# Five GRU steps on a graph: the adjT product of a lane as twelve 512-column matmuls in place of twenty-four of 256

## Chip, cores, metric

One Trainium2 chip, 8 cores, each with two of the 16 batch elements. There is no traffic between cores. The metric is the device time of the slowest core, in microseconds, median of several runs.

## What is computed

`x` is 16 x 512 nodes x 128 features, `adj` 512 x 512. Four residual layers follow each other, each closed by a layer norm. The first is the one that matters here, five steps of a gated unit whose two neighbour sums use the same matrix:

```
for step in range(5):                      # layer 0
    m  = adj @ h                           # m_in = m_out
    av = concat([m, m])
    u3 = h @ u3_w.T + u3_b
    z  = sigmoid(av @ w3_w.T + w3_b + u3)
    r  = sigmoid(av @ w4_w.T + w4_b + u3)
    v  = tanh(av @ w5_w.T + w5_b + (r * h) @ u5_w.T + u5_b)
    h  = (1 - z) * h + z * v
x = layernorm(x + h)
x = layernorm(x + relu(chebyshev(x, adj) @ Theta1 + bias))      # layer 1
x = layernorm(x + attention(x) @ v)                             # layer 2, tanh-capped scores
x = layernorm(x + sum_k T_k(laplacian(adj)) x Ws[k] + bias)     # layer 3
```

## The kernel before

A batch element is a *lane* (`k`, two on a core) and each lane's 512 nodes are cut into two *halves*; a half of a lane is a *unit* (`u` = 0, 1 for lane 0 and 2, 3 for lane 1). Features stand on the 128 partitions, nodes along the free axis. Every unit owns two PSUM banks, `bank0[u]` and `bank1[u]`, each wide enough for 512 fp32 columns; most operations use 256 of them.

Precision comes from a split: a matrix is kept as a rounded part `_hi` (float32r) and a rest `_lo`, and a product is made of three matmuls, hi x hi, hi x lo and lo x hi. So every tensor that PE reads is made twice: ACT copies the rounded part (`m_hi`, `n_hi`, `q_hi`, `t_hi`) and DVE or POOL subtracts to get the rest (`m_lo`, ...).

The work is a list of stages, `STAGES`. A GRU step is A (the product with adjT: `A hi0`, `A lo0`, `A hi1`, `A last`, 12 matmuls of a unit, lines 666, 667 and 673), R (`R u3`, `R w4`, `R w5`, then `r_tanh`, `rh`, `q_hi`, `q_lo`), U (`U w34`, `U u5`, `z_tanh`, `v_tanh`, `h_kept`, `v_taken`, `h_new`) and T (`T turn`, two transposes back to nodes on partitions, then `n_hi`, `n_lo`, `t_hi`, `t_lo`). The first step's product is A0, whose matmuls come in the order in which adjT's four blocks arrive (lines 656 to 660). The last step's T is TL, which goes on with layer 1's norm (`norm summed`, `stats`, `moments`, `var_eps`, `rstd`, `normed`) and `X turn`; then come XA (product with adj), Y, Z and so on.

In A, unit u computes m for its own 256 nodes from all 512 nodes of its lane, so it reads n_hi and n_lo of both halves as weights and `adjT[:, c, own]` as the moving side, and writes 256 columns of `bank1[u]`:

```
def mix_hi(h, mat_hi, mat_lo, start):
    wait("n_hi", k * HALVES + h)
    for c in range(h * HC, (h + 1) * HC):
        pe.matmul(b1, n_hi[k][:, c, :], mat_hi[:, c, own], start=start and c == 0, stop=False)
        pe.matmul(b1, n_hi[k][:, c, :], mat_lo[:, c, own], start=False, stop=False)
```

The two units of a lane load the same n_hi and n_lo as weights, each for itself. `A m_hi` of a unit (ACT) waits for `bank1` of that unit, `A m_lo` (DVE) for its m_hi, `R w4 hi` (PE) for m_hi, `R w4 lo` and `R w5` for m_lo.

The order of instructions on each engine is fixed when the program is built: `timetable()` plays the graph of `OPS` against the table `PLAN`, which has for each operation, stage and unit the time at which it is due; the engines then run their lists in order and wait on semaphores. In the names below, `A hi0 of unit 2` is one such entry. The helper `low` records all subtractions as line 1021 and `copy` all copies as line 865, so tiles tell them apart. The loads from HBM are issued by SP in one row at the start.

Of the kernel before, what the change touches and what calls it, by code (L numbers as in the profile page):

```python
# [1236 lines left out]
```

## Time and profile before

| | us |
|---|---|
| median of 3 runs | 141.42 (141.12 to 141.84) |
| the profiled execution, its own time | 141.21 |
| its span, first to last instruction, slowest core (4) | 139.5 |
| spans of the 8 cores | 138.5 to 139.5 |
| busy: PE, DVE, ACT, POOL | 132.5, 102.5, 90.8, 53.7 |
| last PE matmul group (turn) to end of span | 133.7 to 139.5 |

All rows are of core 4. PE's records are 0.28 us for a 256-column matmul although they are issued closer than that, so they overlap; the distance from one start to the next is the time that one takes. In a merged row (x2, x4) the duration runs from the first start to the last end. DVE and ACT also start the next operation before the record of the last has ended. GRU steps fill the time from about 6 to 81 us.

### The profile page before, as it was taken

The numbers are of one execution on the slowest core, as the hardware profiler recorded it, in microseconds if no ns is written. First come the engines' busy times: TensorE is split into PE (matmuls) and PEld (weight loads), VectorE is DVE, ScalarE is ACT, GpSimd is POOL, SyncE is SP. The second block draws the span as 40 slices with busy tenths as digits, with TensorE's granted clock in tenths as the row PEclk, the third lists the DMA queues.
The fourth block names the chain that finished last, engine by engine and source line by source line (L and its number), as shares of the span: only waits on it lengthen the run. The fifth ranks groups of instructions, "written<-read, shape, count | busy, mean of one in ns | idle before, by whom it ended". The sixth has DMA issues, their size and how long they took to land.

```text
span 139.5 us, 3018 instructions; the slowest of 8 cores (138.5 to 139.5 us)
## 1 busy us (share of the span) xinstructions
PE 132.5 (95%) x1072; PEld 129.8 (93%) x1072; DVE 102.5 (73%) x332; ACT 90.8 (65%) x234; POOL 53.7 (38%) x73
## 2 busy tenths in 40 slices
PE   6989999999999999999999999999999999999950
PEld 6879999999999999999999899999999999999930
DVE  0478888699997869587999987384987985612673
ACT  3767799977686789999967833534697475324220
POOL 1000009969542279999324406320110261420241
PEclk9999999999999999999999999999999999999995
DMA  4999500000000510000000000000000000000112
GB/s 127 199 289 276 223 1 5 0 5 0 0 0 5 50 25 0 7 0 0 2 0 5 2 0 0 5 0 0 0 2 5 0 0 5 0 0 0 42 38 75
DMA packets 2991, 4.86 MB, mean 35 GB/s; under 512 B 544, under 2 KB 1312, under 8 KB 2976
## 3 DMA queue, kind: packets, MB, share of 16 engines
q1 hardware_dynamic: 2976, 4.66, 12.4%
q8 instruction: 9, 0.15, 0.5%
q14 instruction: 6, 0.05, 0.1%
HBM read 4.13 MB, written 0.53 MB: 33 GB/s over the span
## 4 chain that ended last, share of the span: by engine, by line
PE 82%; DVE 7%; DMA 4%; ACT 2%; issue 1%; SPq 1%; POOLq 1%; POOL 0%; DVEq 0%
PE bank L666 10%; PE bank L667 10%; PE bank L673 10%; PE bank L650 6%; PE bank L645 6%; PE bank L646 6%; PE bank L640 6%; PE bank L815 5%; DMA At_f<-adjT 4%; PE bank L727 4%; PE bank L762 3%; PE bank L761 3%; PE bank L767 2%; PE bank L803 1%; PE bank L656 1%; PE bank L659 1%
## 5 line engine op out<-in xcount | busy, mean ns | idle before, releaser
L1187 POOL TENSOR_TENSOR rstd<-rstd,neg_half 128x2 f32<-128x2 f32 x16 | 11.2, 699 | 40.0 <-DVE rstd L1092 40.0
L1183 POOL TENSOR_TENSOR t_lo<-hT,t_hi 128x256 fp32r<-128x256 f32 x16 | 11.8, 738 | 31.3 <-ACT t_hi L865 31.3
L666 PE MATMUL bank<-adjT_hi,n_hi 128*128 128x256 f32 x64 | 16.7, 286 | 0.0
L667 PE MATMUL bank<-adjT_lo,n_hi 128*128 128x256 f32 x64 | 16.5, 282 | 0.0
L865 ACT ACTIVATE n_hi<-bank 128x256 fp32r<-128x256 f32 x24 | 9.4, 390 | 8.7 <-PE bank L762 7.8
L673 PE MATMUL bank<-adjT_hi,n_lo 128*128 128x256 f32 x64 | 12.2, 287 | 0.0
L1021 DVE TENSOR_TENSOR n_lo<-bank,n_hi 128x256 fp32r<-128x256 f32 x24 | 10.1, 420 | 2.9 <-ACT n_hi L865 2.6
L666 PEld LDWEIGHTS bank<-adjT_hi,n_hi 128*128 128x128 f32 x64 | 12.1, 189 | 0.1
L667 PEld LDWEIGHTS bank<-adjT_lo,n_hi 128*128 128x128 f32 x64 | 12.2, 190 | 0.0
L645 PE MATMUL bank<-m_hi,w_hi 128*128 128x256 f32 x40 | 11.6, 293 | 0.0
L1021 DVE TENSOR_TENSOR q_lo<-bank,q_hi 128x256 fp32r<-128x256 f32 x24 | 10.1, 419 | 2.0 <-ACT q_hi L865 1.3
L640 PE MATMUL bank<-ident,hT 128*128 128x128 f32 x56 | 10.8, 274 | 0.3 <-ACT hT L914 0.3
L646 PE MATMUL bank<-m_hi,w_lo 128*128 128x256 f32 x40 | 11.1, 281 | 0.0
L650 PE MATMUL bank<-m_lo,w_hi 128*128 128x256 f32 x40 | 11.0, 289 | 0.0
L891 ACT ACTIVATE bank<-bank,bias 128x256 f32<-128x256 f32 x20 | 9.1, 457 | 2.3 <-PE bank L727 2.1
L865 ACT ACTIVATE q_hi<-bank 128x256 fp32r<-128x256 f32 x24 | 9.3, 386 | 2.1 <-DVE bank L1041 1.7
L895 ACT ACTIVATE v_buf<-bank,bias 128x256 f32<-128x256 f32 x20 | 9.4, 484 | 1.5 <-PE bank L650 1.5
L1021 DVE TENSOR_TENSOR m_lo<-bank,m_hi 128x256 fp32r<-128x256 f32 x20 | 8.2, 419 | 2.6 <-ACT m_hi L865 2.6
L884 ACT ACTIVATE bank<-bank,bias 128x256 f32<-128x256 f32 x20 | 9.1, 455 | 1.5 <-PE bank L650 1.2
L1041 DVE SCALAR_TENSOR_TENSOR bank<-bank,hT 128x256 f32<-128x256 f32 x20 | 8.6, 428 | 1.6 <-ACT bank L884 1.3
L673 PEld LDWEIGHTS bank<-adjT_hi,n_lo 128*128 128x128 f32 x64 | 9.5, 189 | 0.0
L1053 DVE SCALAR_TENSOR_TENSOR bank<-bank,v_buf 128x256 f32<-128x256 f32 x20 | 8.6, 431 | 1.0 <-ACT v_buf L895 0.5
(155 smaller groups left out, 481.0 us busy)
## 6 DMA issues: line engine op xcount, KB each, us to landing
At_f<-adjT SPq DMA_DIRECT2D x4, 256.0 KB, 6.3
A_f<-adj SPq DMA_DIRECT2D x1, 1024.0 KB, 10.9
late_raw<-late_w SPq DMA_DIRECT2D x1, 576.0 KB, 11.5
x_in<-x SPq DMA_DIRECT2D x2, 256.0 KB, 4.8
out<-x_nat SPq DMA_DIRECT2D x4, 128.0 KB, 1.7
w_raw<-w_w SPq DMA_DIRECT2D x1, 384.0 KB, 7.7
dinv_row<-dinv_scratch SPq DMA_DIRECT2D x1, 256.0 KB, 4.9
u_raw<-u_w SPq DMA_DIRECT2D x1, 128.0 KB, 6.6
```

The lines of the kernel that those rows point to most:

```text
L640: mm = pe.transpose(bank0[u][:, c * P:(c + 1) * P], src(c), ident[:])
L645: pe.matmul(dst, w_hi[:, w, :], mv_hi, start=start, stop=False)
L646: pe.matmul(dst, w_lo[:, w, :], mv_hi, start=False, stop=False)
L650: return pe.matmul(dst, w_hi[:, w, :], mv_lo, start=False, stop=stop)
L666: pe.matmul(b1, n_hi[k][:, c, :], mat_hi[:, c, own], start=start and c == 0, stop=False)
L667: pe.matmul(b1, n_hi[k][:, c, :], mat_lo[:, c, own], start=False, stop=False)
L673: mm = pe.matmul(b1, n_lo[k][:, c, :], mat_hi[:, c, own], start=False, stop=c == C - 1)
L865: act.activation(dst, src, ACT.Copy).then_inc(sig[signal][u], 1)
L895: act.activation(v_buf[u][:], b1, ACT.Tanh, bias=bias[:, BV:BV + 1]).then_inc(sig["v_tanh"][u], 1)
L1021: dve.tensor_tensor(dst, src, hi.bitcast(F32), ALU.subtract).then_inc(sig[signal][u], 1)
L1183: pool.tensor_tensor(t_lo[k][:, own], hT[u][:], t_hi[k][:, own].bitcast(F32), ALU.subtract)\
L1187: pool.tensor_tensor(rstd[u][:, 1, :], rstd[u][:, 0, :], neg_half[:, 0:HC], ALU.pow)\
```

## The change

The kinds A0 and A are made once for a lane, with 512 columns, into the whole of `bank1` of the lane's first unit (0 or 2). The graph has one such node for each lane, and a signal of its own, `mixed`. ACT then makes two m_hi from the halves of that bank, one for each unit. Each m_lo waits for both m_hi of the lane, because it reads the bank that the other m_hi reads. `R w5`, which is the first to write `bank1` of its unit again, waits for both m_lo. `T turn` follows the lane's one `A last`. `t_f` becomes a tensor of the lane, and Z x waits for both m_copied. XA and Z stay at 256 columns: the kinds XAW and ZW of `WIDE_KINDS` stand in no stage. `PLAN` is new in all stages, and so is the order on every engine.

```
-PASS, TURN = 120, 165
+PASS, WIDE, TURN = 120, 217, 155
 MIXED_SPLIT = [
-    ("A m_hi", "act", COPY, "m_hi", "bank1"),
-    ("A m_lo", "dve", ELEM, "m_lo", "m_hi"),
+    ("A m_hi", "act", COPY, "m_hi", "mixed"),
+    ("A m_lo", "dve", ELEM, "m_lo", "m_hi@0 m_hi@1"),
 ]
-    "A": [("A hi0", "pe", 4 * PASS, None, "n_hi@0 v_tanh"),
-          ("A lo0", "pe", 2 * PASS, None, "=A_hi0 n_lo@0"),
-          ("A hi1", "pe", 4 * PASS, None, "=A_hi0 n_hi@1"),
-          ("A last", "pe", 2 * PASS, "bank1", "=A_lo0 =A_hi1 n_lo@1")] + MIXED_SPLIT,
+    "A": [("A hi0", "pe", 4 * WIDE, None, "n_hi@0 v_tanh"),
+          ("A lo0", "pe", 2 * WIDE, None, "=A_hi0 n_lo@0"),
+          ("A hi1", "pe", 4 * WIDE, None, "=A_hi0 n_hi@1"),
+          ("A last", "pe", 2 * WIDE, "mixed", "=A_lo0 =A_hi1 n_lo@1")] + MIXED_SPLIT,
-          ("R w5", "pe", W, None, "m_hi m_lo"),
+          ("R w5", "pe", W, None, "m_hi m_lo@0 m_lo@1"),
-    "T": [("T turn", "pe", TURN, "bank0", "=A_last@p h_new"),
+    "T": [("T turn", "pe", TURN, "bank0", "=A_last h_new"),
+WIDE_KINDS = ("A0", "A", "XAW", "ZW")
 PLAN = {
-    "A hi0": { 5: (20925, 21570, 26655, 27735), 9: (32985, 34785, 40995, 40515), 13: (46965, 47445, 54540, 53775),
...
# pe
+                wide = kind in WIDE_KINDS
+                mixed, nodes_out = (bank1[u][:], slice(0, N)) if wide else (b1, own)
+                both = (k * HALVES, k * HALVES + 1)
                     for c in range(h * HC, (h + 1) * HC):
-                        pe.matmul(b1, n_hi[k][:, c, :], mat_hi[:, c, own], start=start and c == 0, stop=False)
-                        pe.matmul(b1, n_hi[k][:, c, :], mat_lo[:, c, own], start=False, stop=False)
+                        pe.matmul(mixed, n_hi[k][:, c, :], mat_hi[:, c, nodes_out], start=start and c == 0, stop=False)
+                        pe.matmul(mixed, n_hi[k][:, c, :], mat_lo[:, c, nodes_out], start=False, stop=False)
                 if op == "R w5":
-                    wait("m_lo")
+                    for unit in both:
+                        wait("m_lo", unit)
                 if op == "Z x":
-                    wait("t_copied")
-                    wait("m_copied")
+                    for unit in both:
+                        wait("m_copied", unit)
+                    for unit in both if wide else (u,):
+                        wait("t_copied", unit)
# act
+                mixed = bank1[k * HALVES][:, own] if wide else b1
                 if op == "A m_hi":
-                    wait("bank1")
-                    copy("m_hi", m_hi[u][:], b1)
+                    wait_mixed()
+                    copy("m_hi", m_hi[u][:], mixed)
# dve
                 if op == "A m_lo":
-                    wait("m_hi")
-                    low("m_lo", m_lo[u][:], b1, m_hi[u][:])
+                    for unit in (k * HALVES, k * HALVES + 1):
+                        dve.wait_ge(sig["m_hi"][unit], at.now("m_hi"))
+                    low("m_lo", m_lo[u][:], bank1[k * HALVES][:, own], m_hi[u][:])
```

How it moves instructions is seen at three places. In the rows `bank_0` stands for either bank of unit 0, and so on.

First, DVE in the start-up, from the second lane's n_lo (x_in) to the split of the w weights. Before:

```order
L1025 SCALAR_TENSOR_TENSOR n_lo<-x_in,n_hi 128x256 x2
L1021 TENSOR_TENSOR m_lo<-bank_0,m_hi 128x256
L1021 TENSOR_TENSOR t_lo<-hT,t_hi 128x256
L950 TENSOR_TENSOR w_sum<-w_raw 128x384
L953 TENSOR_TENSOR w_sum<-w_sum 128x128
L1021 TENSOR_TENSOR t_lo<-hT,t_hi 128x256
```

Of the changed kernel, from the second t_lo on:

```order
L1042 TENSOR_TENSOR t_lo<-hT,t_hi 128x256
L978 SCALAR_TENSOR_TENSOR w_lo<-w_sum,w_hi 128x384
L1042 TENSOR_TENSOR m_lo<-bank_0,m_hi 128x256 x2
L1042 TENSOR_TENSOR m_lo<-bank_2,m_hi 128x256 x2
L988 TENSOR_TENSOR w_lo<-bank_3,w_hi 128x128
```

Unit 0's m_lo stood ahead of w_sum; all four m_lo, two a lane, now stand behind w_lo.

Second, PE in the last GRU step of lane 1, from `R w5` of unit 2 (m_hi, m_hi, m_lo of bank_2) to the first `U u5` (q_hi). Before:

```order
L645 MATMUL bank_2<-m_hi,w_hi 128x256
L646 MATMUL bank_2<-m_hi,w_lo 128x256
L650 MATMUL bank_2<-m_lo,w_hi 128x256
L666 MATMUL bank_0<-adj_hi,n_hi 128x256
L667 MATMUL bank_0<-adj_lo,n_hi 128x256
L666 MATMUL bank_0<-adj_hi,n_hi 128x256
L667 MATMUL bank_0<-adj_lo,n_hi 128x256
L673 MATMUL bank_0<-adj_hi,n_lo 128x256 x2
L645 MATMUL bank_3<-q_hi,w_hi 128x256
L646 MATMUL bank_3<-q_hi,w_lo 128x256
```

Of the changed kernel, from the two `R w4 lo`:

```order
L658 MATMUL bank_2<-m_lo,w_hi 128x256
L658 MATMUL bank_3<-m_lo,w_hi 128x256
L653 MATMUL bank_2<-m_hi,w_hi 128x256
L654 MATMUL bank_2<-m_hi,w_lo 128x256
L658 MATMUL bank_2<-m_lo,w_hi 128x256
L653 MATMUL bank_3<-m_hi,w_hi 128x256
L654 MATMUL bank_3<-m_hi,w_lo 128x256
L658 MATMUL bank_3<-m_lo,w_hi 128x256
L653 MATMUL bank_2<-q_hi,w_hi 128x256
L654 MATMUL bank_2<-q_hi,w_lo 128x256
L658 MATMUL bank_2<-q_lo,w_hi 128x256
```

The six matmuls of `XA hi0` and `XA lo0` (adj_hi, adj_lo) that stood between R and U of lane 1 have gone to a later place.

Third, DVE at the same place: lane 1's m_lo, lane 0's norm (x_nat, stats, moments, rstd) and lane 1's rh (bank_2<-bank_2,hT). Before:

```order
L1021 TENSOR_TENSOR m_lo<-bank_2,m_hi 128x256
L1075 SCALAR_TENSOR_TENSOR x_nat<-bank_1,x_in 128x256
L1041 SCALAR_TENSOR_TENSOR bank_3<-bank_3,hT 128x256
L1083 BN_STATS stats<-x_nat 128x6 x2
L1088 BN_AGGR moments<-stats 128x2 x2
L1041 SCALAR_TENSOR_TENSOR bank_2<-bank_2,hT 128x256
L1092 TENSOR_SCALAR rstd<-moments 128x2
L1021 TENSOR_TENSOR q_lo<-bank_3,q_hi 128x256
```

Of the changed kernel:

```order
L1097 SCALAR_TENSOR_TENSOR x_nat<-bank_0,x_in 128x256
L1105 BN_STATS stats<-x_nat 128x6 x2
L1042 TENSOR_TENSOR m_lo<-bank_2,m_hi 128x256 x2
L1097 SCALAR_TENSOR_TENSOR x_nat<-bank_1,x_in 128x256
L1110 BN_AGGR moments<-stats 128x2 x2
L1105 BN_STATS stats<-x_nat 128x6 x2
L1063 SCALAR_TENSOR_TENSOR bank_2<-bank_2,hT 128x256
L1114 TENSOR_SCALAR rstd<-moments 128x2
L1110 BN_AGGR moments<-stats 128x2 x2
L1063 SCALAR_TENSOR_TENSOR bank_3<-bank_3,hT 128x256
L1042 TENSOR_TENSOR q_lo<-bank_2,q_hi 128x256
```

Both m_lo of lane 1 are now neighbours, and unit 0's norm sum and stats stand ahead of them; unit 1's stand ahead of rh of unit 2.

## Rows read from the trace of the kernel before

**Rows 1.** the page: busy us, granted clock in slices, last chain by engine

```profile
PE 132.5 (95%) x1072; PEld 129.8 (93%) x1072; DVE 102.5 (73%) x332; ACT 90.8 (65%) x234; POOL 53.7 (38%) x73
...
PEclk9999999999999999999999999999999999999995
...
PE 82%; DVE 7%; DMA 4%; ACT 2%; issue 1%; SPq 1%; POOLq 1%; POOL 0%; DVEq 0%
```

**Rows 2.** cores: median span and granted clock of a die

```profile
die 1 (median of its cores): 139.0 us, clock 0.993
```

**Rows 3.** windows: us, then busy (x count) PE, PEld, DVE, ACT, POOL, clock, DMA

```profile
6.00:12.00 6.00, 5.27 (x37) 4.72 (x37) 4.59 (x11) 4.34 (x13) 0.00 (x0) 1.00 0.93 261
30.00:40.00 10.00, 10.00 (x86) 10.00 (x86) 9.37 (x28) 7.59 (x20) 7.51 (x11) 1.00 0.00 0
70.00:80.00 10.00, 9.94 (x83) 9.60 (x83) 9.49 (x35) 6.95 (x20) 3.60 (x5) 1.00 0.01 2
```

**Rows 4.** timeline of PE: start us, recorded us, engine and line

```profile
40.28 0.38 PE L640 MATMUL bank<-ident,hT 128*128 128x128 f32 x2
...
40.62 0.27 PE L645 MATMUL bank<-m_hi,w_hi 128*128 128x256 f32 x1
...
41.33 0.28 PE L666 MATMUL bank<-adjT_hi,n_hi 128*128 128x256 f32 x1
...
42.28 0.40 PE L673 MATMUL bank<-adjT_hi,n_lo 128*128 128x256 f32 x2
```

**Rows 5.** timeline of PE, 76.7 to 77.9 us

```profile
76.76 0.40 PE L673 MATMUL bank<-adj_hi,n_lo 128*128 128x256 f32 x2
...
77.88 0.28 PE L727 MATMUL bank<-m_hi,w_hi 128*128 128x256 f32 x1
```

**Rows 6.** timeline of all engines, 75.0 to 77.3 us

```profile
75.05 0.42 DVE L1021 TENSOR_TENSOR m_lo<-bank,m_hi 128x256 fp32r<-128x256 f32 x1
...
75.39 0.41 DVE L1075 SCALAR_TENSOR_TENSOR x_nat<-bank,x_in 128x256 f32<-128x256 f32 x1
...
75.73 0.36 PE L650 MATMUL bank<-m_lo,w_hi 128*128 128x256 f32 x1
...
76.05 0.47 DVE L1083 BATCH_NORM_STATS2 stats<-x_nat 128x6 f32<-128x128 f32 x2
...
76.29 0.44 ACT L884 ACTIVATE bank<-bank,bias 128x256 f32<-128x256 f32 x1
...
76.77 0.43 DVE L1041 SCALAR_TENSOR_TENSOR bank<-bank,hT 128x256 f32<-128x256 f32 x1
...
77.24 0.38 ACT L865 ACTIVATE q_hi<-bank 128x256 fp32r<-128x256 f32 x1 [0.20 <-DVE bank L1041]
```

**Rows 7.** timeline of PE, 118.9 to 119.9 us

```profile
118.98 1.03 PE L767 MATMUL bank<-t_f,late_sum 128*128 128x256 f32 x4
119.84 0.38 PE L761 MATMUL bank<-late_raw,t_f 128*128 128x128 f32 x2
```

**Rows 8.** timeline of DVE in the start-up

```profile
11.84 0.42 DVE L1021 TENSOR_TENSOR m_lo<-bank,m_hi 128x256 fp32r<-128x256 f32 x1 [0.16 <-ACT m_hi L865]
...
12.80 0.55 DVE L950 TENSOR_TENSOR w_sum<-w_raw 128x384 f32<-128x384 f32 x1
...
14.32 0.55 DVE L957 SCALAR_TENSOR_TENSOR w_lo<-w_sum,w_hi 128x384 fp32r<-128x384 f32 x1
```

**Rows 9.** tile w_raw: issue and landing of its load

```profile
L594 SPq DMA_DIRECT2D w_raw<-w_w x1: 433/433/433, 4.1 to 4.1; - x1
...
DMA to landing us min/median/max: 7.7/7.7/7.7
```

**Rows 10.** timeline of PE, the second step's first product

```profile
21.49 0.36 PE L666 MATMUL bank<-adjT_hi,n_hi 128*128 128x256 f32 x1
```

**Rows 11.** timeline of PE and ACT, 22.05 to 22.85 us

```profile
22.05 0.38 PE L640 MATMUL bank<-ident,hT 128*128 128x128 f32 x2
...
22.46 0.39 ACT L865 ACTIVATE n_hi<-bank 128x256 fp32r<-128x256 f32 x1
```

More of the change, by code:

```diff
@@ L125 @@
           ("Y n_lo", "dve", ELEM, "n_lo", "n_hi")],
-    "Z": [("Z x", "pe", 400, None, "t_copied m_copied"),
+    "Z": [("Z x", "pe", 400, None, "t_copied m_copied@0 m_copied@1"),
           ("Z hi0", "pe", 4 * PASS, None, "=Z_x n_hi@0"),
@@ L196 @@
 QK_UNIT = UNITS - 1
-FIRST_XA = {layer: j for layer in (1, 3) for j, stage in enumerate(STAGES) if stage == ("XA", layer)}
+FIRST_XA = {layer: j for j, (kind, layer) in enumerate(STAGES) if kind in ("XA", "XAW")}
 for layer, lo in [(1, "adj lo"), (3, "lap lo")]:
@@ L315 @@
-    24: (89734, 87016, 95548, 97313), 28: (105417, 107319, 112370, 117149), }, "norm var_eps": {
-    20: (72274, 75863, 82101, 81974), 24: (90985, 88267, 96799, 99676), 28: (107959, 109468, 113926, 118705),
-    32: (129902, 126558, 133219, 132360), },
[80 rows of a table added]
+    23: (80334, 80734, 89306, 89861), 31: (115469, 116936, 127129, 125198), }, "norm moments": {
+    20: (72686, 73626, 79729, 80391), 24: (87350, 89725, 97217, 99946), 28: (104234, 108104, 112801, 118638),
+    32: (125010, 127954, 131651, 130792), }, "norm n_hi": { 20: (75371, 76658, 81992, 83734),
@@ new lines @@
+    28: (106726, 110389, 114838, 120780), }, "norm n_lo": { 20: (76170, 77135, 82484, 84211),
+    28: (107203, 110866, 115315, 121257), }, "norm normed": { 20: (74516, 75708, 81352, 83094),
+    24: (88701, 91209, 98449, 101803), 28: (106086, 109544, 114033, 120140), 32: (126242, 129186, 133216, 132024), },
+    "norm rstd": { 20: (73781, 74978, 80489, 81814), 24: (87852, 90479, 97719, 100448),
+    28: (105209, 108814, 113303, 119140), 32: (125512, 128456, 132486, 131294), }, "norm stats": {
@@ L321 @@
-    "adjT hi": (5442, 6900, 7700, 8900,), "adjT lo": (6114, 7572, 8372, 9572,), "biases": (13385,),
-    "degree": (28275, 31940, 34215, 35380,), "diagonal": (27020, 31220, 33300, 34660,), "dinv": (40072,),
-    "dinv row": (40172,), "keep warm": (4630, 7204,), "lap diagonal": (51782, 54672, 57562, 61082,),
-    "lap hi": (54408, 56995, 60656, 63601,), "lap lo": (59752, 61722, 64452, 65842,),
-    "lap rows": (50172, 52422, 55312, 58202,), "lap scaled": (53440, 56121, 59475, 62727,), "negative": (42083,),
[3 rows of a table removed]
+    "adj hi": (22992, 24083, 24910, 25958,), "adj lo": (24200, 26980, 29760, 32540,),
@@ new lines @@
+    "adjT hi": (5970, 6900, 7700, 8900,), "adjT lo": (6642, 7572, 8372, 9572,), "biases": (13050,),
+    "degree": (27229, 29820, 34232, 36172,), "diagonal": (26320, 29100, 31880, 34660,), "dinv": (40672,),
+    "dinv row": (40772,), "keep warm": (4610, 8143,), "lap diagonal": (52414, 54664, 57554, 60444,),
+    "lap hi": (54786, 56632, 60864, 63238,), "lap lo": (61084, 63114, 64504, 66534,),
+    "lap rows": (50804, 53054, 55304, 58194,), "lap scaled": (53341, 55664, 59683, 61648,), "negative": (40899,),
[3 rows of a table added]
@@ L329 @@
 }
-BEGINS = [0] + [STAGES.index(stage) for stage in (("XA", 1), ("G", 2), ("XA", 3))]
+BEGINS = [0] + [j for j, (kind, _) in enumerate(STAGES) if kind in ("XA", "XAW", "G")]
 LAYER = [max(layer for layer, at in enumerate(BEGINS) if at <= j) for j in range(len(STAGES))]
@@ L341, with of_lane @@
         GIVEN[-1][op[3]] = GIVEN[-1].get(op[3], 0) + 1
+def of_lane(i):
+    (_, engine, *_), j = LIST[i]
+    return engine == "pe" and STAGES[j][0] in WIDE_KINDS
 def name_of(key):
@@ L402, in graph @@
                 assert not what.startswith("=")
-        for u in range(UNITS):
+        for u in range(0, UNITS, HALVES if of_lane(i) else 1):
             lane, h = divmod(u, HALVES)
             unit = {"": u, "0": lane * HALVES, "1": lane * HALVES + 1, "p": lane * HALVES + 1 - h}
-            nodes[u, i] = (engine, us, [(unit[whose], b) for b, whose in follows]
+            nodes[u, i] = (engine, us, [(lane * HALVES if of_lane(b) else unit[whose], b) for b, whose in follows]
                            + [n for n in SHARED_FOR.get((name, j), []) if n[0] != "qk lo" or u == QK_UNIT])
@@ L672, in mix_lo @@
                     for c in range(h * HC, (h + 1) * HC):
-                        mm = pe.matmul(b1, n_lo[k][:, c, :], mat_hi[:, c, own], start=False, stop=c == C - 1)
+                        mm = pe.matmul(mixed, n_lo[k][:, c, :], mat_hi[:, c, nodes_out], start=False, stop=c == C - 1)
                     if h == HALVES - 1:
-                        mm.then_inc(sig["bank1"][u], 1)
+                        mm.then_inc(sig["mixed" if wide else "bank1"][u], 1)
                 t_own = t_hi[k][:, own], t_lo[k][:, own]
@@ L760, in emit @@
                         s = slice(c * P, (c + 1) * P)
-                        pe.matmul(bank0[u][:, s], t_f[u][:, s], x_weights[1], start=True, stop=False)
+                        t_nodes = t_f[k][:, own.start + c * P:own.start + (c + 1) * P]
+                        pe.matmul(bank0[u][:, s], t_nodes, x_weights[1], start=True, stop=False)
                         mm = pe.matmul(bank0[u][:, s], m_f[u][:, s], x_weights[2], start=False, stop=True)
@@ L859, in emit, with wait_mixed @@
                 pair = bank0[u][:].rearrange("p (c n) -> p c n", c=HC)
+                wide = kind in WIDE_KINDS
+                mixed = bank1[k * HALVES][:, own] if wide else b1
                 def wait(signal):
                     act.wait_ge(sig[signal][u], at.now(signal))
+                def wait_mixed():
+                    if wide:
+                        act.wait_ge(sig["mixed"][k * HALVES], at.now("mixed"))
+                    else:
+                        wait("bank1")
                 def copy(signal, dst, src):
@@ L909, in emit @@
                     wait("bank0")
-                    copy("t_copied", t_f[u][:], b0)
+                    copy("t_copied", t_f[k][:, own], b0)
                 if op == "Z hT":
-                    wait("bank1")
+                    wait_mixed()
                     b = B_REL if layer == 1 else B_OUT
-                    act.activation(hT[u][:], b1, ACT.Relu if layer == 1 else ACT.Identity, bias=cols[:, b:b + 1])\
+                    act.activation(hT[u][:], mixed, ACT.Relu if layer == 1 else ACT.Identity, bias=cols[:, b:b + 1])\
                         .then_inc(sig["hT_copied"][u], 1)
@@ L929, in emit @@
                 if op == "XA m":
-                    wait("bank1")
-                    copy("m_copied", m_f[u][:], b1)
+                    wait_mixed()
+                    copy("m_copied", m_f[u][:], mixed)
             schedule(order["act"], emit, shared)
```

51 lines of the change are left out of this document (23 added, 28 removed), and 167 rows, old and new, of tables (PLAN, SHARED_PLAN).

## The prediction

> **What bounds the kernel now.** I read the page first, then clocks and spans of the cores, the windows, and last the timeline, because PE's busy figure can't be trusted here. The page says PE 132.5 us of 139.5, and PE is 82% of the chain that ended last; the granted clock stays at the upper level, 2.4 GHz, from start to tail [rows 1], and the cores agree [rows 2]. The windows show PE at 10.00 of 10.00 us in the GRU [rows 3]. But a 256-column matmul is recorded as 0.28 us while the next starts 0.12 us after it, so a wait of up to 0.16 us hides inside "busy". What counts is start to start. In the adjT product at 41.33 us eight matmuls start before the ninth at 42.28: 0.95 us, **0.119 us each** [rows 4]. The windows say it too: 86 starts in 10 us, transposes included, are 0.116 each [rows 3]. So for most of the run PE issues back to back, and the time is start-up, plus PE's slots, plus the few places where a slot comes late, plus the tail.
>
> PE is not alone: DVE works 9.37 us of 10 between 30 and 40 us, and 9.49 between 70 and 80 [rows 3]. That second stretch has one of the late places, where the last GRU step meets the layer norm. From 76.76 to 77.88 us PE issues five matmuls, R's and U's last with two of XA; five slots are 0.60 us, so 0.53 is lost [rows 5]. Behind it stands one chain: R w4 lo of unit 2 is issued at 75.73, its r_tanh starts on ACT at 76.29, rh on DVE at 76.77 (it stood behind lane 0's stats), q_hi on ACT at 77.24 [rows 6]. The wait is in DVE's queue, not in PE.
>
> **The change, part by part.**
>
> *1. Half the matmuls, twice as wide.* A lane's product was 24 matmuls of 256 columns and becomes 12 of 512. In the four steps of kind A that is 4 x 2 x 12 = 96 pairs. A pair costs 2 x 0.119 = 0.238 us. No row has a 512-column matmul. Lower bound: 512 columns at 2.4 GHz, 0.213. Upper bound: the pair itself, 0.238. The nearest row is L767, fp32 on both sides, whose four instructions start at 118.98 with the next line at 119.84: 0.215 us each, each with a weight load of its own [rows 7]. Another reading is "columns plus what 256 of them have on top": 0.119 - 0.107 = 0.012, giving 0.225. I take 0.216, since L767 is a spacing that was measured, at twice the narrow one's length, with the load hidden. Saved: 96 x 0.022 = **2.1 us** (at 0.238 nothing, at 0.225 1.2, at 0.213 2.4).
>
> The Trainium skill has a rule against this term: by "TensorE: Matmul & The Clock Gate", section "Back-to-back issue gap", the isolated warm gap is the columns over 2.4 GHz plus 2.5 ns. By it a pair would cost 0.218 us and one of 512 columns 0.216, and the change would be worth 96 x 0.0026 = 0.25 us. The trace disagrees at 256 columns (0.119 measured, 0.109 by the rule) and agrees on L767's 0.215.
>
> *2. The first step (A0).* Lane 0's 12 pairs run while adjT's blocks still arrive (PE is busy 5.27 us of the 6 from 6 to 12 us [rows 3]), so they give nothing. Lane 1's 12 run on a busy PE: 12 x 0.022 = 0.26. The order changes as well. Unit 0's m_lo stood on DVE at 11.84 us, ahead of w_sum at 12.80; now both m_lo of lane 0 stand behind w_lo, which starts at 14.32 today [rows 8]. I walked the new order. The w weights have landed at 4.1 + 7.7 = 11.8 us [rows 9], so without m_lo ahead of it w_sum can start some 0.5 us sooner, and w_lo is done near 14.4. PE comes to R w4 hi at about 15.3, later than now because it has finished lane 1's whole product by then, and doesn't wait; m_lo of unit 0 is ready at 15.05. Going on in the same way, the first A hi0, now at 21.49 us [rows 10], starts at about 21.77, but with U w34 and U u5 of unit 3 (six slots, 0.71 us) already behind it. So 21.49 + 0.71 - 21.77 = **0.43 us saved** (bounds 0 and 0.8: a walk over sixty entries can be off by that).
>
> *3. Both halves end together.* Before, unit 0's m_hi and m_lo were made while PE worked on unit 1's half. Now ACT gets two m_hi at once, and each m_lo waits for both m_hi. Say the product's last matmul is issued at s. Its record should be 0.28 + 0.11 = 0.39 us; m_hi takes 0.38 to 0.39 (as q_hi in the row), the second starting 0.26 later; m_lo takes 0.42 and its slot is 75.39 - 75.05 = 0.34 [rows 6]. So the second m_lo is there at about s + 1.9, against 1.2 for a unit alone. In the middle of the GRU the order has enough between. The tightest place is A hi0 of unit 0, which needs n_hi: from the turn's issue at 22.05 to n_hi's end at 22.85 is 0.80 us [rows 11]; the least that stands between in the new order is the turn (0.22: two transposes and a matmul take 0.34 from 40.28 to 40.62 [rows 4]) and five slots, 0.82. I allow **-0.2 us** for the whole middle (bounds 0 and -1.0).
>
> *4. The last step, lane 1.* This place gets worse. Before, six XA matmuls of lane 0 stood between R w5 of unit 2 and unit 3's U u5. Now R w5 of both units is followed directly by U u5 of unit 2, and all of XA comes later; on DVE, unit 0's norm sum and stats stand ahead of both m_lo. From s, with the durations of [rows 6]: unit 0's turn ends at s + 0.6; norm sum 0.65; stats 1.1 to 1.6 (a record of 0.47); m_lo of unit 2 at 1.6, of unit 3 at 1.94, done at 2.36; R w4 lo 2.04 and 2.38; R w5 until 3.2. Unit 2's r_tanh runs from 2.36 to 2.81, but rh waits on DVE behind unit 1's norm sum, unit 0's moments and unit 1's stats until 3.3; q_hi is 3.75 to 4.14. U u5 hi starts at 4.16, where PE without any wait would be at 2.81: 1.35 lost. U u5 lo waits for q_lo, which stands behind unit 3's rh, 0.32 more; X turn and U w34 of unit 3 about 0.2. In all 1.9 us against 0.53 now: **-1.35 us** (bounds -0.4, if DVE finds its norm work early, and -2).
>
> *5. The rest.* Y, Z, G, S and the second XA have the same matmuls in an order dealt anew: 0, +-0.3. Z x's wait for the other unit's m_copied costs nothing: that product ended at least one unit's product (1.4 us) earlier. The tail after 133.7 us is one unit's norm and store, unchanged.
>
> Sum: 2.1 + 0.43 - 0.2 - 1.35 = 1.0 us, from the profiled execution's own 141.21 (span 139.5, 1.7 around it). That run is 0.2 under the median, 141.42, so on the median **140.4 us**, -0.7%.
>
> **Rivals.** A measurement of this kernel can tell about 0.5% from no change, 0.7 us: faster is under 140.7, slower over 142.1.
> A. The forecast, 139.6 to 140.7: 0.45.
> B. The last step's extra loss doesn't come, nor the middle's: DVE's norm work there isn't larger than before, only paired. 2.1 + 0.43 = 2.5: 138.9. Against it: the place is late already, with six fillers in it [rows 5]. 0.17.
> C. The wide matmul costs 0.225: 1.2 in place of 2.1, sum 0.1: 141.3, no change. For it: the narrow one's 0.012 over its columns. 0.22. The Trainium skill's gap rule gives nearly the same by the other way, a pair that was already cheap: 0.25 + 0.43 - 1.55, 142.3; the narrow row speaks against it, and its chance is 0.01 within C.
> D. Slower, by one mechanism: at each of the eight wide products of kind A, PE waits for the second m_lo, 0.7 us later than for a unit alone. It decides from 0.27 us a product on, where it eats term 1; at 0.5 it costs 4.0, and with the sum of 1.0 the time is 144.4. For it: DVE at 9.37 of 10. Against it: a lane's whole R or U stands between. 0.11.
> E. The clock. With 0.213 of 0.216 us streaming the array is denser than at 0.107 of 0.119. At the lower level, 1.2 GHz, each us of PE's work takes two: five us there give 145.4. Against it: 1.00 in every window of [rows 3] with eight cores at work. 0.05. The Trainium skill names a drop of this kind (same page, Part 1, the peak-current limiter: three cores of a die in dense matmuls take the die to 13/16); this trace of eight cores shows none.
>
> **Numbers.** Faster: A 0.43, B 0.17, 0.05 of C: 0.65. Slower: D and nearly all of E, 0.15. Same: the rest of C and of A, 0.20. The range leaves out D and E and little below B: 138.8 to 141.7. The likeliest case alone is 139.6 to 140.7.
>
> **What would show it.** Step 1: the 512-column lines start 0.216 us apart; 0.225 or more is C. Step 2: the first A hi0 near 21.8 us, unit 3's U before it. Step 3: between narrow matmuls in the middle no distance over 0.2 except behind a turn, where 0.20 is ordinary. Step 4: in the last step PE late by some 1.4 us ahead of U u5 hi of unit 2, near 75 us, with DVE working through. The forecast is wrong if that hole is small (B), if holes of 0.3 us follow every product (D), or if the clock's row falls (E).

## The result and the profile after

The kernel after takes **143.07 us** (median of 7 runs, 142.16 to 143.67) against 141.42: the ratio is 1.0112, 95% interval 1.0081 to 1.0144. It is 1.1% slower, where 0.7% faster was forecast, and above the range's upper end of 141.7. The profiled execution took 143.07 as well; its longest core spans 141.4 us, against 139.5. One more execution of the kernel before took 143.81 us; it counts as disturbed (the slower of the chip's two states), and is in neither the median nor the ratio.

The page of the kernel after, lines that answer to [rows 1] (the third is the last chain by engine):

```profile
PE 133.2 (94%) x952; PEld 124.5 (88%) x952; DVE 100.8 (71%) x332; ACT 90.4 (64%) x234; POOL 54.0 (38%) x73
...
PEclk9999999999999999999999999999999999999998
...
PE 85%; DVE 7%; ACT 3%; issue 1%; POOLq 1%; POOL 0%; DVEq 0%; ACTq 0%
```

120 fewer PE records, 0.7 us more "busy": busy time still says nothing here. Spans and clocks of cores, which answer to [rows 2], say more:

```profile
core 0: 140.0 us, clock 0.999
...
core 4: 141.3 us, clock 0.997
core 5: 141.4 us, clock 0.997
core 6: 140.1 us, clock 0.997
core 7: 141.3 us, clock 0.996
```

Five cores are near 140.0 and three at 141.3 and more. So there are two questions: why the typical core is 1.1 us longer (the median core of a run spans 140.15 in the median run; before, 139.05), and why a few are 1.3 beyond that. The kernel waits for the slowest. In six of the seven runs the longest core spans 141.2 to 141.9 us and the time is 142.96 to 143.67; in the seventh no core is over 140.4, and it is 142.16.

**The wide matmul.** PE's timeline on core 0, columns as in [rows 4]:

```profile
37.76 0.40 PE L674 MATMUL bank<-adjT_hi,n_hi 128*128 128x512 f32 x1
38.00 0.40 PE L675 MATMUL bank<-adjT_lo,n_hi 128*128 128x512 f32 x1
38.23 0.39 PE L674 MATMUL bank<-adjT_hi,n_hi 128*128 128x512 f32 x1
38.46 0.40 PE L675 MATMUL bank<-adjT_lo,n_hi 128*128 128x512 f32 x1
38.69 0.29 PE L658 MATMUL bank<-t_lo,w_hi 128*128 128x256 f32 x1
```

Four start in 0.93 us, **0.232 each**, and that is the median between 22.5 and 74 us on every core too (some 88 a core, distances under 0.26 us). The forecast had 0.216. The pair costs 0.238 [rows 4]; 96 pairs give 0.6 us, not 2.1. The Trainium skill ("TensorE: Matmul & The Clock Gate", section "Back-to-back issue gap": columns over 2.4 GHz plus 2.5 ns for the isolated gap) gives 0.216 too. The trace disagrees with it at both widths, by 10 ns at 256 columns and by 16 at 512.

The windows of core 5, which answer to [rows 3], count 70 starts in 10 us where 86 stood:

```profile
6.00:12.00 6.00, 5.04 (x18) 3.99 (x18) 4.46 (x10) 3.98 (x11) 0.00 (x0) 1.00 0.98 287
30.00:40.00 10.00, 10.00 (x70) 9.25 (x69) 9.63 (x25) 8.01 (x23) 7.99 (x12) 1.00 0.01 2
```

**The start-up.** PE's timeline on core 0, then on core 5:

```profile
5.11 1.06 PE L629 MATMUL bank<-ones 128*128 128x128 f32 x4
7.13 0.50 PE L667 MATMUL bank<-adjT_hi,n_hi 128*128 128x512 f32 x1 [0.96 <-ACT adjT_hi L840]
7.47 0.40 PE L668 MATMUL bank<-adjT_hi,n_lo 128*128 128x512 f32 x1
...
9.33 0.40 PE L667 MATMUL bank<-adjT_hi,n_hi 128*128 128x512 f32 x1
9.56 0.39 PE L668 MATMUL bank<-adjT_hi,n_lo 128*128 128x512 f32 x1
```

```profile
7.13 0.79 PE L667 MATMUL bank<-adjT_hi,n_hi 128*128 128x512 f32 x1 [0.96 <-ACT adjT_hi L840]
7.72 0.63 PE L668 MATMUL bank<-adjT_hi,n_lo 128*128 128x512 f32 x1
8.14 0.63 PE L664 MATMUL bank<-adjT_lo,n_hi 128*128 128x512 f32 x1
...
10.70 0.41 PE L667 MATMUL bank<-adjT_hi,n_hi 128*128 128x512 f32 x1
10.95 0.40 PE L668 MATMUL bank<-adjT_hi,n_lo 128*128 128x512 f32 x1
```

The two cores do the same up to 7.13 us. Then core 0 issues wide matmuls 0.23 apart where nothing holds it up (a first one after a wait takes 0.34), core 5 0.43 apart until 10.7 us, and 0.25 and 0.23 after that. 512 columns in 0.43 us are the lower level, 1.2 GHz, although the granted clock of 6 to 12 us reads 1.00. The Trainium skill, same page, section "Wait — 56ns, not 53.3ns?", has 426.7 ns for 512 columns while the array is cold; this trace agrees. Cores 4, 5 and 7 do this, and their first A hi0 of the second step starts at 23.3 to 23.5 us, on the others at 21.8 to 22.3. Ahead of the rise PE had stood still for 0.96 us (its four warming matmuls end at 6.17), waiting for adjT hi block 0, which ACT now makes behind x's copies at 6.42 in place of 5.63. In the kernel before, the product began at 6.07 to 6.32 on every core, and all were at the upper level by 7.3.

**A lane's units end together.** Start-up on core 0, all engines:

```profile
20.55 0.42 DVE L1080 SCALAR_TENSOR_TENSOR hT<-kept,bank 128x256 f32<-128x256 f32 x1 [0.19 <-issue]
20.62 0.28 PE L654 MATMUL bank<-q_hi,w_lo 128*128 128x256 f32 x1
21.02 0.20 PEld L648 LDWEIGHTS bank<-ident,hT 128*128 128x128 f32 x2 [0.33 <-DVE hT L1080]
21.03 0.44 PE L648 MATMUL bank<-ident,hT 128*128 128x128 f32 x2
```

PE comes to unit 0's T turn at 20.74 and stands 0.29 until h_new is there. The last GRU step on core 0, answering to [rows 5] and [rows 6]:

```profile
74.59 0.38 PE L648 MATMUL bank<-ident,hT 128*128 128x128 f32 x2
74.92 0.72 PE L658 MATMUL bank<-m_lo,w_hi 128*128 128x256 f32 x2
75.35 0.81 ACT L905 ACTIVATE bank<-bank,bias 128x256 f32<-128x256 f32 x2 [1.31 <-PE bank L658]
75.60 0.45 DVE L1105 BATCH_NORM_STATS2 stats<-x_nat 128x6 f32<-128x128 f32 x2
75.97 0.41 DVE L1063 SCALAR_TENSOR_TENSOR bank<-bank,hT 128x256 f32<-128x256 f32 x1
76.08 0.28 PE L658 MATMUL bank<-m_lo,w_hi 128*128 128x256 f32 x1
76.42 0.38 ACT L886 ACTIVATE q_hi<-bank 128x256 fp32r<-128x256 f32 x1 [0.26 <-DVE bank L1063]
76.86 0.39 PE L653 MATMUL bank<-q_hi,w_hi 128*128 128x256 f32 x1 [0.50 <-ACT q_hi L886]
```

From 76.08 to 76.86 is 0.78 us for one slot of 0.12: 0.66 lost ahead of U u5 hi of unit 2, as forecast in kind. From the turn at 74.59 to 75.48 are two transposes and two R w4 lo, 0.46 of slots in 0.89 us: another 0.43 lost, where R w4 lo waits for m_lo. Below, a *slot* is the start-to-start time of an instruction that nothing delays, and a *loss* is the sum of PE's start-to-start times over a stretch, less the slots' own price (0.119, 0.232, 0.11 for a transpose). From T turn of unit 1 on, five microseconds lose **1.45 us**; in the kernel before 0.50. The middle, from the second step's first product to that turn, loses 0.5 to 0.6 against 0.1. On core 0 it is spread over distances that are 0.07 to 0.09 too long, some seven more of them than before; five follow a product's first matmul, where a fresh n_hi is needed, and the cause of the others was not read.

The typical core: 0.6 (wide) - 0.4 (start-up) - 0.45 (middle) - 0.95 (last step) + 0.15 (the rest) = 1.1 us longer (rounded), as its span. The late clock on some core gives the rest: the slowest core of a run was 0.6 above the run's median before, and is 1.2 now, though not for this cause alone: x, adjT and the weights land at other times on each core.

### The profile page after: what moved, and what is told of

Same layout as the page of the kernel before. It is cut to its first block, busy times and chain, and to the rows that moved or that the text cites. A ratio compares the mean times of both kernels' runs of the same rounds, so it can differ in the third digit from the quotient of the medians.

```text
span 141.4 us, 2798 instructions; the slowest of 8 cores (139.8 to 141.4 us)
## 1 busy us (share of the span) xinstructions
PE 133.2 (94%) x952; PEld 124.5 (88%) x952; DVE 100.8 (71%) x332; ACT 90.4 (64%) x234; POOL 54.0 (38%) x73
## 4 chain that ended last, share of the span: by engine, by line
PE 85%; DVE 7%; ACT 3%; issue 1%; POOLq 1%; POOL 0%; DVEq 0%; ACTq 0%
PE bank L674 11%; PE bank L675 10%; PE bank L681 10%; PE bank L648 7%; PE bank L653 6%; PE bank L658 6%; PE bank L654 6%; PE bank L828 5%; PE bank L736 4%; PE bank L771 3%; PE bank L772 3%; PE bank L780 2%; PE bank L624 2%; PE bank L667 2%; PE bank L668 2%; PE bank L664 2%
## 5 line engine op out<-in xcount | busy, mean ns | idle before, releaser
L674 PE MATMUL bank<-adjT_hi,n_hi 128*128 128x512 f32 x32 | 13.0, 406 | 0.0
L675 PE MATMUL bank<-adjT_lo,n_hi 128*128 128x512 f32 x32 | 12.6, 394 | 0.0
L658 PE MATMUL bank<-m_lo,w_hi 128*128 128x256 f32 x40 | 10.7, 289 | 0.0
L1042 DVE TENSOR_TENSOR m_lo<-bank,m_hi 128x256 fp32r<-128x256 f32 x20 | 7.6, 418 | 4.0 <-ACT m_hi L886 3.8
L681 PE MATMUL bank<-adjT_hi,n_lo 128*128 128x512 f32 x32 | 10.0, 399 | 0.0
L1070 DVE SCALAR_TENSOR_TENSOR kept<-bank,hT 128x256 f32<-128x256 f32 x20 | 8.3, 418 | 1.6 <-ACT bank L912 1.4
L886 ACT ACTIVATE m_hi<-bank 128x256 fp32r<-128x256 f32 x20 | 6.8, 388 | 3.8 <-PE bank L681 2.4
L1213 POOL TENSOR_TENSOR n_lo<-x_nat,n_hi 128x256 fp32r<-128x256 f32 x8 | 6.0, 744 | 8.0 <-ACT n_hi L886 8.0
```

Source lines behind the costliest of these rows:

```text
L658: return pe.matmul(dst, w_hi[:, w, :], mv_lo, start=False, stop=stop)
L674: pe.matmul(mixed, n_hi[k][:, c, :], mat_hi[:, c, nodes_out], start=start and c == 0, stop=False)
L675: pe.matmul(mixed, n_hi[k][:, c, :], mat_lo[:, c, nodes_out], start=False, stop=False)
L681: mm = pe.matmul(mixed, n_lo[k][:, c, :], mat_hi[:, c, nodes_out], start=False, stop=c == C - 1)
L886: act.activation(dst, src, ACT.Copy).then_inc(sig[signal][u], 1)
L1042: dve.tensor_tensor(dst, src, hi.bitcast(F32), ALU.subtract).then_inc(sig[signal][u], 1)
```

## The experiments

Chips differ by a few tenths, so every ratio is to the kernel before on the same chip. "A late core" is one 0.8 us or more above the median core of its run.

**Width alone.**

```
-pe.matmul(bank1[u][:], n_hi[k][:, c, :], adjT_hi[:, c, :], ...)
+for part in (slice(0, HN), slice(HN, N)):
+    pe.matmul(bank1[u][:, part], n_hi[k][:, c, :], adjT_hi[:, c, part], ...)
```

> The kernel after, with each 512-column matmul of the adjT products issued as two of 256 columns into the two halves of the same bank; order, waits and buffers stay as in the kernel after. Theory (the trace after shows 0.232 us from start to start of a 512-column matmul against 0.119 of a 256-column one): 96 pairs cost 0.238 against 0.232, so this run is only about 0.6 us slower than the kernel after, near 143.6. Rival (the forecast's 0.216, with the rest of the trace's 0.232 being stalls that the records do not show): 96 x 0.022 = 2.1 us slower than the kernel after, near 145.2. In both the slowest core still has its first ones of these products at the low clock.

Measured 143.37 us (ratio 1.0124 [1.0097, 1.0151]). The median core of a run went from 140.15 to 140.77, **0.6 us**, although the edit splits the 24 wide matmuls of the first step too: pairs cost little more than wide ones, and the rival's 2.1 is excluded. It also says that order, waits and banks together, without a wide matmul, cost the typical core 1.7 us against the kernel before; it doesn't part the merge from the new `PLAN`. The expectation's last sentence missed: in the trace none of the eight cores has its first products at the lower level.

**The price per width,** on the upper clock level, by itself.

```
+for width in (512, 384, 256, 128):
+    for n in range(12):
+        pe.matmul(spare[:, 0:width], n_hi[0][:, n % C, :], adjT_hi[:, n % C, 0:width], ...)
```

> The kernel before, with matmuls added at the end of TensorE's program whose results are unused: float32r with weights and moving tiles that change each time, 512, 384, 256 and 128 columns, 12 of each; then 512 and 256 columns with one moving block, with one block of weights, and 6 fp32 products of ident with 512 and 256 columns. Theory (the whole trace of the kernel after): start to start 0.232 us at 512 columns and 0.119 at 256, so about 0.113 us for each 256 more, 0.175 at 384, and 0.110 at 128 where something other than columns bounds it; changing weights is not what costs, since one block of weights gives the same. Rival 1 (the moving tile's reads): one moving block makes 512 columns cost 0.216. Rival 2 (loading changing weights): one block of weights makes it 0.216. Rival 3 (the rate is 0.216 and the 0.232 is particular to the kernel's places): 0.216 in all of them.

PE's timeline on core 0 with each shape kept apart; a row is a group of 12, so the difference of two starts over 12 is about the price (of the third row the next start is 141.25; the first row's 0.2375 has one slow distance in it, so the medians are taken):

```profile
134.87 3.02 PE L826 MATMUL bank<-adjT_hi,n_hi 128*128 128x512 f32 x12
...
137.72 2.27 PE L826 MATMUL bank<-adjT_hi,n_hi 128*128 128x384 f32 x12
...
139.83 1.59 PE L826 MATMUL bank<-adjT_hi,n_hi 128*128 128x256 f32 x12
```

The medians of the starts are 0.232 (512 columns), 0.174 (384), 0.1195 (256) and 0.112 (128). With one moving block 0.2305 and 0.120, with one block of weights 0.227 and 0.120: neither rival brings 0.216. 128 columns cost nearly what 256 do, so something other than columns sets that slot. From 256 on each further column costs 0.43 to 0.45 ns; 256 of them at that rate are 0.110 to 0.115 of the 0.1195, and hardly anything is left on top that a wider matmul could save. The fp32 products say where the forecast's number came from: each instruction leaves two records (six gave twelve), 0.216 us apart at 256 columns and 0.429 at 512. L767 [rows 7] was such a pass of 256 fp32 columns, and its four records were two instructions. It lasts as long as 512 at one per cycle would, but it is no measurement of them.

**The late clock.** More warming matmuls ahead of the product (`FILLS = 2, 2` becomes `4, 2`, eight PE records in place of four), and then the pause made shorter:

> The kernel after, with four warming matmuls in place of two in PE's gap ahead of the first product (their results are unused). Theory (cores 4, 5 and 7 lose about 1.3 us because PE pauses from 6.17 to 7.13 us and its clock rises there only at 10.5 us): the gap is partly filled, every core's clock is at the upper level by 7.5 us, the slowest core's span falls from 141.4 to about 140.1 and the time to about 142.2; the other five cores stay at 140.0. Rival (those three cores are slow whatever PE does, or the late rise comes from the cold half of the program ahead of it): three cores stay 1.3 us behind, time 143.1.

```
+move(order, 'act', ('adjT hi', 0), ('X0 hT', 0, 0))
+move(order, 'dve', ('adjT lo', 0), ('X0 t_lo', 0, 0))
```

> The kernel after, with two instructions put back to the place in the order of their engines that they have in the kernel before: ACT's adjT hi block 0 ahead of hT[0], DVE's adjT lo block 0 ahead of t_lo[0]. Theory (the start-up is later because the first adjT block waits behind the copies of x): the first product starts at about 6.3 us in place of 7.13, PE's pause is as short as before, no core's clock rises late, A hi0 of step 5 starts at about 21.2 in place of 21.8 to 22.3 and 23.4, and the time is about 141.9. Rival (PE's start-up is bounded by what comes later, the adjT blocks 1 to 3 and unit 2's x): only the late clock goes, time near 142.3. Second rival (neither): 143.1.

The first took 142.22 (1.0055 [1.0030, 1.0079]), the second 142.15 (1.0048 [1.0032, 1.0065]). No core of 96 was late, against 7 of 56. The first edit filled the pause on three cores of the traced eight only (0.11 to 0.63 us left); on the other five PE still stood for 0.8 to 0.9 us and was at the upper level behind it, so the length of the pause by itself is not the cause. PE on core 5, with the moves:

```profile
6.58 0.71 PE L682 MATMUL bank<-adjT_hi,n_hi 128*128 128x512 f32 x1 [0.41 <-ACT adjT_hi L855]
7.13 0.40 PE L683 MATMUL bank<-adjT_hi,n_lo 128*128 128x512 f32 x1
7.36 0.44 PE L679 MATMUL bank<-adjT_lo,n_hi 128*128 128x512 f32 x1
```

The product begins 0.55 us sooner, and still the first A hi0 comes at 21.6 to 22.2 us; the median core is 140.05 in place of 140.15. So the late adjT block costs only through the clock: 0.9 us of the time. The typical core's 0.4 arises later, at T turn. The same order tried on the kernel before, with narrow matmuls:

> The kernel before, narrow products and all, with adjT hi block 0 moved on ACT behind t_hi[0] and t_hi[1] of x, and adjT lo block 0 on DVE behind t_lo[0] and t_lo[1]: the order that the kernel after has there. Theory (the order alone, with no wide matmul, makes the start-up late and lets some cores' clock rise late): PE's pause ahead of the first product grows to about 1 us, the clock rises at about 10.5 us on some cores (4, 5, 7 the likeliest), the typical core is 0.3 to 0.8 us and the slowest 1.3 to 1.8 us longer: time near 142.7. Rival (the late rise belongs to the wide matmuls): typical core 0.3 to 0.8 us longer, no core late, time near 141.9.

141.41 us, 1.0006 [0.9984, 1.0028]: no change in the median, a miss for both. But its runs fall in two groups, six at 141.0 to 141.4 and four at 141.9 to 142.1. The profiled one is of the second: cores 1, 5 and 6 at 140.2 to 140.3 us, the others at 138.8 to 139.5. PE on core 5:

```profile
10.22 0.41 PE L674 MATMUL bank<-adjT_hi,n_hi 128*128 128x256 f32 x1
10.43 0.36 PE L675 MATMUL bank<-adjT_hi,n_lo 128*128 128x256 f32 x1
10.63 0.28 PE L671 MATMUL bank<-adjT_lo,n_hi 128*128 128x256 f32 x1
10.75 0.28 PE L674 MATMUL bank<-adjT_hi,n_hi 128*128 128x256 f32 x1
```

0.21 apart, then 0.12: the late rise needs no wide matmul. Here the product starts at 6.85 us, between 6.3 and 7.13, and the late cores come in fewer runs. What decides which core rises late stays open: in the kernel after cores 2 and 3 had pauses of 1.3 to 1.4 us, cores 0, 1 and 6 the same 0.96 as core 5, and all rose in time.

A span alone doesn't tell a late clock from a late load. Over all runs with wide products or their split form, 28 cores of 224 were late where adjT's block stands behind x's copies, and 7 of 288 where it doesn't or where the warming was added; of the kernel before, 8 of 520. Of each run one execution has a trace. In these, eight cores stay at the lower level until past 10 us, all of them with the late block, and of the 40 traced cores with the moves or the warming none does. Three late cores were at the upper level all along. One of them, core 5 of the split run, waited 0.66 us for lane 1's x; the others are core 2 of the run with both sets of moves below, where PE waited for x_in, and core 7 of the run with doubled stats, where DVE waited for the w weights:

```profile
11.87 0.44 PE L671 MATMUL bank<-ident,x_in 128*128 128x128 f32 x2 [0.77 <-DMA x_in<-x]
```

```profile
14.30 0.56 DVE L972 TENSOR_TENSOR w_sum<-w_raw 128x384 f32<-128x384 f32 x1 [2.28 <-DMA w_raw<-w_w]
```

**The last step's order.** Eight entries moved: on VectorE two ahead of lane 1's m_lo and five ahead of unit 1's norm sum, and one on PE:

```
+move(order, 'dve', ('norm moments', 20, 0), ('A m_lo', 17, 2))
+move(order, 'dve', ('norm var_eps', 20, 0), ('A m_lo', 17, 2))
+move(order, 'dve', ('norm normed', 20, 0), ('norm summed', 20, 1))
...
+move(order, 'pe', ('X turn', 20, 1), ('XA hi1', 21, 0))
```

> The kernel after, with eight instructions of the last GRU step moved in the order of their engines: on VectorE moments and var_eps of unit 0's norm ahead of m_lo[2]; rh[2], rh[3], q_lo[2], normed[0] and q_lo[3] ahead of summed[1]; on TensorE X turn[1] ahead of XA hi1[0]. Theory (TensorE loses 1.45 us in the five microseconds from T turn[1] of stage 20, against 0.50 in the kernel before, because lane 1's two units end together behind norms that were placed for units that end apart): the loss falls to 0.7 to 0.9 and the median core's span from 140.1 to about 139.5; the slowest core's late clock is untouched, so the time falls by 0.6 to about 142.5. Rival (the loss is the length of the chain of lane 1, which no order shortens): it stays at 1.4 us, 143.1.

> The kernel after with the moves of two other runs together: adjT hi block 0 and adjT lo block 0 put back ahead of the copies of x in the start-up, and the eight moves in the last GRU step. Theory (the two losses are independent): no core's clock rises late, the loss of the last step falls by 0.6, time 142.15 - 0.6 = 141.5, level with the kernel before (141.42). Rival (the last step's order does not matter): 142.15.

145.54 (1.0300 [1.0266, 1.0333]) and 145.32 (1.0272 [1.0236, 1.0308]): by the ratios 2.7 us worse than the kernel after and 3.2 worse than the start-up's moves alone, a miss for theory and rival in both. The loss rose from 1.45 to 1.82, and PE lost 2.0 more behind those five microseconds. PE in the first, on core 0:

```profile
75.70 0.72 PE L679 MATMUL bank<-m_lo,w_hi 128*128 128x256 f32 x2 [0.45 <-DVE m_lo L1063]
...
80.34 0.28 PE L696 MATMUL bank<-adj_lo,n_hi 128*128 128x256 f32 x1
81.61 0.74 PE L702 MATMUL bank<-adj_hi,n_lo 128*128 128x256 f32 x4 [0.99 <-POOL n_lo L1234]
```

The moments wait for the stats right ahead of them (74.34 to 74.83), so m_lo starts at 75.22, 0.5 us later than in the kernel after when the 0.28 by which this core runs late is taken off, and later PE waits 1.0 us for unit 0's n_lo. The moves were bad ones: they show how tight the queue is, not what sets the hole. So VectorE's work there was made less, and then more, with the order left alone.

```
-done = dve.bn_stats(stats[u][:, c, :], summed[:, c, :])
+done = dve.bn_stats(stats[u][:, c, :], summed[:, c, 0:16])      # units 0, 1; normed likewise
```

> The kernel after, but in the layer norm after the last GRU step the stats and the normalising of lane 0's two units read and write only the first 16 of each 128 columns (the rest stays unnormalised, so the numbers of the output change). This takes some 0.8 us of VectorE's work out of the stretch from 74 to 79 us and changes no order. Theory A (VectorE's queue sets the hole: its instructions stand end to end from 73.1 to 78.8 us in the kernel after): TensorE's loss of 1.45 us in the last GRU step falls to 0.8 or less, and every core's span by some 0.6. Theory B (the chain m_hi, m_lo, r_tanh, rh, q_hi of a lane whose units end together sets it; VectorE's queue adds only what m_lo and rh wait there, 0.4 and 0.1): the loss is 1.0 to 1.1, the spans 0.3 to 0.4 shorter. Theory C (the queue plays no part): 1.45, no change.

```
+dve.bn_stats(stats_unused[:, c, :], summed[:, c, :])            # unit 1, ahead of its stats
```

> The kernel after, with unit 1's stats after the last GRU step made twice (the first time into a tile that nothing reads): 0.35 to 0.4 us more work on VectorE ahead of rh of unit 2. Theory A and B of the run with thin norms (rh follows that queue directly): TensorE's loss in the last GRU step grows by 0.3 to 0.4, from 1.45 to 1.8, every core's span with it. Theory C: the loss stays at 1.45.

PE on core 0 ahead of U u5 hi, with the thin norms and then with the doubled stats, to be held against 76.08 and 76.86:

```profile
75.61 0.28 PE L658 MATMUL bank<-m_lo,w_hi 128*128 128x256 f32 x1
76.31 0.39 PE L653 MATMUL bank<-q_hi,w_hi 128*128 128x256 f32 x1 [0.42 <-ACT q_hi L886]
```

```profile
75.80 0.28 PE L659 MATMUL bank<-m_lo,w_hi 128*128 128x256 f32 x1
76.98 0.39 PE L654 MATMUL bank<-q_hi,w_hi 128*128 128x256 f32 x1 [0.90 <-ACT q_hi L887]
```

With less work on VectorE the loss is 1.11 on every core (theory B's 1.0 to 1.1) and the cores without the late clock span 139.3 to 139.8, 0.4 less; 142.72 us, with 8 late cores of 56. With more the loss is 1.86, +0.42 for 0.37 of stats, as A and B have it. Yet the spans stayed at 140.0, the time at 143.06: the middle was 0.3 shorter for another cause (below). So VectorE's queue sets at least 0.35 of the hole, and extra work lengthens it one to one. The rest fits the chain from m_hi to q_hi of a lane whose two units end together; that part is argued, not tried by itself. A last order, with nothing ahead of what it needs:

```
+move(order, 'dve', ('A m_lo', 17, 2), ('norm stats', 20, 0))
+move(order, 'dve', ('A m_lo', 17, 3), ('norm stats', 20, 0))
+move(order, 'dve', ('R rh', 18, 2), ('norm stats', 20, 1))
...
```

> The kernel after, with the start-up's two moves (adjT block 0 ahead of the copies of x on ACT and VectorE) and in the last GRU step m_lo[2], m_lo[3] ahead of stats[0] on VectorE, rh[2], var_eps[0] and rh[3] ahead of stats[1], and on TensorE U w34 of unit 3 ahead of X turn of unit 0. No instruction is put ahead of one that it needs. Theory B (the chain of lane 1): m_lo and r_tanh are 0.35 us earlier, the loss falls from 1.45 to about 1.1, the time from 142.15 (start-up moves alone) to 141.8. Theory A (VectorE full from end to end: what one gains another loses, and n_hi[0] for XA comes no sooner): the loss moves but not the end, 142.1. By neither is it below the kernel before, 141.4.

142.80 (1.0104 [1.0076, 1.0132]), longer than either theory had it; loss 1.78. On core 0:

```profile
76.53 0.28 PE L675 MATMUL bank<-q_hi,w_lo 128*128 128x256 f32 x1
77.26 0.39 PE L679 MATMUL bank<-q_lo,w_hi 128*128 128x256 f32 x1 [0.45 <-DVE q_lo L1063]
```

The wait left R w4 lo (0.43 there before, 0.04 now), U u5 hi still loses 0.70, and 0.61 came anew at U u5 lo: q_lo stands behind the stats that rh had overtaken. That is theory A's picture of a full queue; the 0.35 that B promised was not won. Its median core, 140.3, is no shorter than without the moves.

**Forty-eight bytes.** The doubled stats had brought a new tile. In that run PE's 256-column slots between 22.5 and 74 us averaged 118.2 ns in place of 119.2 (distances under 160 ns, all cores). The tile alone, in the kernel before, and in the kernel after with the start-up's moves:

```
+stats_unused = sb("stats_unused", [P, HC, 6])
```

> The kernel before, with one tile of 48 bytes a partition that nothing writes or reads, so that the tiles placed after it stand 48 bytes further on. In the run with the doubled stats, which had this tile, TensorE's 256-column slots in the middle measured 118.4 ns in place of 119.4 on the average and the middle was 0.3 us shorter. Theory 1 (the place of the tiles did that): here too the slots fall to 118.4 or less, and the time by 0.3 to 0.8 us, to about 140.9. Theory 2 (it came from the doubled stats or from chance): 119.0 and 141.4, no change.

> The kernel after with the start-up's two moves (adjT block 0 ahead of the copies of x on ACT and VectorE) and the same unused tile of 48 bytes. Theory 1 (the tiles' place shortens the slots): the middle is 0.3 us shorter than without it, 141.8 in place of 142.15. Theory 2: 142.15. In neither is it below the kernel before.

**141.08** against 141.44, 0.9976 [0.9961, 0.9991], the slots 118.6 in place of 119.0: a quarter of a per cent, at the low edge of what was expected, and the shortest time of all kernels here. With the wide product 141.96 (1.0056 [1.0030, 1.0082]), between the two theories' times, its middle 0.3 us shorter and its median core 139.6 in place of 140.05. So theory 1 holds for the kernel after; for the kernel before the time is at its edge and the slots fall short of it. Which tile's place matters is open.

## Why the prediction was wrong

**Step 1 failed, in its price:** "I take 0.216, since L767 is a spacing that was measured, at twice the narrow one's length". It is 0.232, and 2.1 us became 0.6. L767 was another kind of product with the length I looked for, and its four records, read as four instructions, were two passes each of two. The sweep shows 0.43 to 0.45 ns for each column beyond 256. Even rival C's 0.225 was too low; the upper bound, "the pair itself", was nearly the answer. This alone turns the forecast's sum from 1.0 saved to 0.5 lost.

**Step 2 failed in its sign:** 0.43 saved was forecast, about 0.4 was lost. The weights part held: PE did not wait for w_lo (done at 14.0 us, R w4 hi of unit 0 at 15.0, 15.3 forecast). Then the walk missed the 0.29 us at T turn of unit 0 and 0.13 at the first A hi0, and lane 1's twelve wide matmuls gave 0.1 in place of 0.26; so the typical core is at 22.05 us, not 21.77. The base was off as well: 21.49 [rows 10] is core 4, the latest of eight; the median core had 20.94.

**A step that was missing:** adjT hi block 0 behind x's copies on ACT. By the order it costs 0.8 us of start, and PE's start proved to be hidden. Its price is the clock: 0.9 us of the time. Rival E had the lower level in it, but for density in the middle, at 145.4; what came is 3.5 us in the start-up on some cores, of narrow products as well.

**Step 3 right in sign, low:** 0.45 for 0.2, within its bounds. In the middle no distance is more than 0.1 too long, so D did not come.

**Step 4 right in place and mechanism, too large:** PE stands ahead of U u5 hi of unit 2 near 76 us with VectorE working through; 0.95 more lost against 1.35 forecast. The walk's s is 72.95 us, and m_lo came close to its s + 1.6:

```profile
74.46 0.74 DVE L1042 TENSOR_TENSOR m_lo<-bank,m_hi 128x256 fp32r<-128x256 f32 x2
```

r_tanh at 75.35 is on the walk too (75.31), but rh came at 75.97 where 76.25 was walked, and q_hi with it. So PE had lost 1.1 us by U u5 hi and not 1.35, and behind it 0.1 at each of the two places that were given 0.32 and 0.2. Steps 3 and 4 missed by 0.25 and 0.4 in opposite directions: that their sum is nearly right is luck.

**Step 5:** 0.15 gained, within 0.3.

With the measured sizes: 0.6 - 0.4 - 0.45 - 0.95 + 0.15 = 1.05 lost on the typical core and 0.6 more between the median and the slowest core, 143.1. With the pause shortened that last distance is 0.35, less than in the kernel before, which is how the late clock comes to 0.9.

## What to carry over

Take a slot's price only from rows of the same data kind and width, since equal length is no kinship; where there is none, the price of the two halves is the likelier end. Merging two products that ended one after the other buys fewer instructions and pays with the overlap of their chains; here the merge and the order planned for it cost 1.7 us for 0.6. Whatever stands ahead of an engine's first real work is part of the change: compare its start on all eight cores, not on the slowest.

## What the runs showed of the hardware

Float32r matmuls of 128 x 128 weights, start to start at the upper clock level: 0.112 us at 128 columns, 0.1195 at 256, 0.174 at 384, 0.232 at 512; a pass of fp32, 0.216 at 256 and 0.429 at 512. After a pause of 0.7 to 1.0 us at 6 us, eight traced cores stayed at 1.2 GHz until 10.5 us, and others with the same pause in the same execution did not; where the product began sooner or more warming matmuls stood ahead of it, none of 40 traced cores did. A load that landed late made a core as late as that. Moving tiles by 48 bytes a partition changed the average 256-column slot by 0.4 to 1 ns and the whole run by 0.34 us.
